# Transforms and projections of a decoder block from three split matmuls to plain float32 matmuls, with new orders on every engine

## The chip, the cores and the metric

The kernel runs on the 8 NeuronCores of one Trainium2 chip. Each core takes 4 of the 32 batches and does the whole block for them; the cores do not exchange data. A core has a TensorE (PE in the profile), which multiplies matrices from SBUF into the eight banks of PSUM, a VectorE (DVE), a ScalarE (ACT) and a GpSimd (POOL) for work on rows and elements, and a SyncE (SP), which issues the transfers here. POOL works on SBUF alone. The engines run their own queues strictly in order and wait for each other by semaphores. The metric is the device time of one execution, in microseconds, of the slowest core.

## What is computed

For each batch there are 256 rows of 256 numbers and a context of the same size. Three sublayers follow each other, each adding to the rows:

```python
x = x + attn(layernorm(x))          # spectral: unit_projection of q, k, v; bind; running sum; unbind
x = x + xattn(layernorm(x), ctx)    # 16 heads of 16, softmax over 256 keys, then Wo and gelu, two layernorms
x = x + ffn(layernorm(x))           # sigmoid(xr Wr) * (relu(xk Wk)^2 Wv), with the row before mixed in

def unit_projection(x):
    f = jnp.fft.fft(x)
    f = f / (jnp.abs(f) + EPS)
    return jnp.fft.ifft(f).real
# x_k = ifft(fft(keys) * fft(values)); s = cumsum(x_k, axis=1); out = ifft(fft(s) * conj(fft(query)))
# xattn: Kp = ctx @ Wk + bk; Vp = Kp @ Wv + bv; O = Qp + softmax(Qp Kp / 4) Vp, per head
```

All is linear between the products of spectra, so the inverse transforms inside cancel: the kernel goes from the normed rows to spectra with a weight that already holds the Fourier matrix, multiplies the spectra, sums them over the rows, and turns back once.

## The kernel before

Each core holds its 4 batches in SBUF; a batch is two tiles of 128 rows. The engines' programs are written out by hand: at the end of each engine's block stands one call after another, `spec_kv(1, 0)`, `maxima(0, 3)`, and so on (L822 to L996 for PE, L1205 to L1355 for ACT, L1620 to L1822 for DVE, L1886 to L1955 for POOL, L508 to L555 for SP), and that order is all that decides what runs when, with the semaphores. A table, BANK, says into which PSUM bank each step of each batch goes, and two more which pair of banks each head pair's scores take.

At the start, three weights of the first sublayer are freed of their row means on DVE (`row_sums_of`) and multiplied with the Fourier matrix on PE (`fold(0)` to `fold(2)`, L610). Then for each batch: `x_stats`, `x_moments`, a power on POOL and `h_norm` give the normed rows; `turn_h` transposes them on PE; `spec_kv` and `spec_q` (L629, L642) multiply them with the folded weights; ACT takes squares and a copy out (`spec_kv_out`, `spec_q_out`), forms logarithms and exponentials for 1/|f|; DVE and POOL form the complex product of key and value (`kv_real`, `kv_imag` and their sums) and scale it (`bind`); `cumsum` (L648) is a product with a triangle; `unit`, `g_real`, `g_imag` multiply the sums with the query's spectrum; `turn_g` and `inverse` (L667) turn back; `residual` adds. The second sublayer follows with `h2_norm`, `turn_h2`, `proj_q` (L679), and with `proj_k` (L696) and `proj_v` (L702) on the context. Queries and keys are then stacked by transfers into q_stack and k_stack, 16 rows of each head and part. For each of 8 head pairs `max_scores` (L709) makes scores whose row maxima DVE takes (`maxima`, L1467); the maxima go through POOL, PE, ACT and a transfer (`m_parts`, `turn_m`, `m_rows_out`, `stack_m`) back into q_stack as extra rows; `exp_scores` (L733) makes the scores again, transposed and less the maxima, ACT takes the exponential (`exps`, L1136), and `attend` (L747) multiplies with the values. `turn_on`, `proj_o` and a gelu follow, then the FFN.

Most transforms and projections are done in split form. An operand is taken apart into a high part, rounded to the fast matmul type float32r, and a low part, the rest; three matmuls, high x high, high x low and low x high, replace one float32 product (`rows_times` L574, `turned_times` L584, and `spec_kv`). The high part is written by ACT as it takes the operand out of PSUM (`h_high`, `g_high`, `h2_high`, `bound_high`, `c_high`, `weight_high`, `fold_high`), and the low part by DVE or POOL behind it (`h_low`, `g_low`, `h2_low`, `bound_low`, `c_low`, `weight_low`, `fold_low`). The FFN's products, proj_o and the folds are plain float32 matmuls on unsplit operands already (`full_rows_times`, L594). `keep_warm(n, b)` (L602) puts n matmuls on a tile of zeros into the queue, whose results nobody reads.

Of the kernel before, what the change touches and what calls it, by code (L numbers as in the profile page):

```python
# [6 lines left out]
ALU = mybir.AluOpType  # L7
# [18 lines left out]
LOWS_BY_POOL = 2  # L26
# [18 lines left out]
    "fold": (6, 1, 4),  # L45
    "turn_h": (7, 1, 7, 6),
    "spec_q": (2, 0, 5, 0),
    "cumsum": (0, 2, 0, 6),
    "turn_g": (6, 7, 1, 6),
    "inverse": (1, 1, 7, 2),  # L50
    "turn_h2": (5, 5, 5, 0),
    "proj_q": (5, 2, 2, 3),
    "turn_q": (0, 7, 3, 4),
    "proj_k": (4, 1, 4, 5),
    "proj_v": (3, 1, 4, 3),
    "turn_m": (0, 6, 7, 4),
    "sum_wo": (7,),
    "turn_on": (0, 2, 6, 5),
    "proj_o": (5, 7, 3, 7),
    "turn_h3": (1, 0, 2, 4),  # L60
    "ffn_k": (2, 4, 1, 7),
    "ffn_r": (4, 0, 0, 2),
    "ffn_v": (1, 7, 5, 3),
    "spec_kv": ((5, 1), (1, 2), (2, 0), (2, 4)),
    "turn_o": ((0, 1), (1, 1), (2, 3), (4, 2)),
    "attend": ((2, 4), (0, 6), (2, 6), (0, 7)),
}
N_PAIR = (
# [4 lines left out]
)  # L73
T_PAIR = (
# [4 lines left out]
)  # L79

def decoder_kernel(nc, x, ctx, attn_w, wq, wk, wv, wo, rows, columns, wr_t, wk_t, wv_t, dft, idft, squares, out):

    with ExitStack() as stack:
# [7 lines left out]
        wf = sb("wf", [P, 2, DC, 3, D], F32R)  # L91
        wq_sb = sb("wq_sb", [P, 2, DC, D], F32R)
        wk_sb = sb("wk_sb", [P, 2, DC, D], F32R)
        wv_sb = sb("wv_sb", [P, 2, DC, D], F32R)
        idft_sb = sb("idft_sb", [P, 2, DC, D], F32R)
        tri_r = sb("tri_r", [P, 2, P], F32R)
# [19 lines left out]
        hT = sb("hT", [P, 2, DC, S], F32R)  # L116
# [9 lines left out]
        bound_parts = sb("bound_parts", [P, 2, ST, D], F32R)  # L126
# [56 lines left out]
        tri = cut(sq_flat, DC * D, 2, P)  # L183
        wk_raw, wv_raw, idft_raw, wq_raw = (cut(late, i * DC * D, DC, D) for i in range(4))
# [1821 lines left out]
```

## Time and profile before

| | us |
|---|---|
| median of 3 runs | 188.85 (188.78 to 190.01) |
| the profiled execution | 190.41 |
| its span on the slowest core (core 4) | 188.6 |
| the spans of its eight cores | 180.1 to 188.6 |
| PE busy, float32 weights loaded beside it | 160.7 (85%), 122.9 |
| DVE busy | 147.8 (78%) |
| ACT busy | 120.3 (64%) |
| POOL busy | 98.2 (52%) |

The span runs from the first to the last instruction of a core; 1.8 us of the profiled time lie around it. Busy shares are means over the whole span. Matmuls are pipelined: a row's length in the timeline runs to the end of the last one, and the next row begins before that, so the cost of a run of matmuls in a full queue is the distance from its start to the next start. PEclk is the clock granted to PE, as a share of 2.4 GHz. A group's line names the output and the inputs by the tensors' own names; several tensors share memory and appear under the name of the first, so h_sb may be h or xr, spec may be wo, and banks is any PSUM bank.

### The profile page before, as it was taken

The page shows a single profiled execution, that of the slowest core. Times are in us where ns is not written, and L with a number is a line of the kernel's source. Part 1 is how long each engine was busy: PE and PEld are TensorE (multiplying, and loading weights), DVE is VectorE, ACT ScalarE, POOL GpSimd, SP SyncE. Part 2 cuts the span into 40 slices and gives each one's busy share as a digit, 9 for nine tenths or more (in the row PEclk, how much of TensorE's full clock was granted, in tenths as well). Part 3 has the DMA queues.
Part 4 walks back from the last instruction along what each step waited for, and adds up shares of the span by engine and source line. Part 5 has one row for each costly group of instructions (what it writes and reads, how often), then busy time and mean ns, then how long its engine had stood idle before and what let it go on. Part 6 is the DMA issues. An engine that isn't in the chain of part 4 may idle for free.

```text
span 188.6 us, 3525 instructions; the slowest of 8 cores (180.1 to 188.6 us)
## 1 busy us (share of the span) xinstructions
PE 160.7 (85%) x1176; PEld 122.9 (65%) x1176; DVE 147.8 (78%) x326; ACT 120.3 (64%) x187; POOL 98.2 (52%) x152
## 2 busy tenths in 40 slices
PE   7479988895989797886999998697999999879991
PEld 5358977684878595774575564575566457757880
DVE  0588999898679899988736797359799986999842
ACT  2046899884986857425429989209699977634430
POOL 4098965886823979861622016314384863465000
PEclk9999999999699999978559999758899999999999
DMA  4898019290029267309000599500000000000131
GB/s 121 214 288 242 16 57 148 28 156 7 2 62 160 66 104 129 38 25 153 5 0 14 145 203 191 146 0 3 0 10 0 5 3 2 0 0 0 56 111 56
DMA packets 14025, 13.99 MB, mean 74 GB/s; under 512 B 1400, under 2 KB 13240, under 8 KB 14008
## 3 DMA queue, kind: packets, MB, share of 16 engines
q1 hardware_dynamic: 14008, 13.78, 35.1%
q8 instruction: 9, 0.15, 0.4%
q14 instruction: 8, 0.07, 0.2%
HBM read 6.24 MB, written 1.05 MB: 39 GB/s over the span
## 4 chain that ended last, share of the span: by engine, by line
PE 32%; DVE 30%; issue 11%; POOL 8%; ACT 7%; DMA 5%; SPq 3%; DVEq 0%; ACTq 0%; POOLq 0%
PE banks L759 6%; PE banks L598 6%; DVE neg_max L1472 5%; PE banks L589 4%; PE banks L719 4%; PE banks L742 3%; DVE kv_odd L1494 3%; DVE x_sb L1586 3%; DMA x_sb<-in_x 3%; DVE stats L1389 3%; DMA k_stack<-k_parts 3%; PE banks L571 2%; POOL rstd L1847 2%; PE banks L806 2%; POOL h_sb L292 2%
## 5 line engine op out<-in xcount | busy, mean ns | idle before, releaser
L1472 DVE TENSOR_REDUCE neg_max<-banks 128x4 f32<-128x1024 f32 x32 | 38.1, 1216 | 11.7 <-PE banks L719 11.4
L1140 ACT ACTIVATE probs<-banks 128x1024 f32<-128x1024 f32 x32 | 31.3, 1025 | 5.8 <-PE banks L742 5.3
L719 PE MATMUL banks<-k_stack,q_stack 48*128 48x256 f32 x128 | 16.2, 351 | 4.2 <-issue 2.5
L759 PE MATMUL banks<-probs,v_sb 128*32 128x256 f32 x256 | 18.9, 421 | 0.0
L742 PE MATMUL banks<-q_stack,k_stack 51*128 51x256 f32 x128 | 14.9, 323 | 3.2 <-DVE neg_max L1472 1.5
L719 PEld LDWEIGHTS banks<-k_stack,q_stack 48*128 48x128 f32 x128 | 11.3, 225 | 8.7 <-issue 4.7
L742 PEld LDWEIGHTS banks<-q_stack,k_stack 51*128 51x128 f32 x128 | 9.9, 193 | 9.6 <-issue 3.2
L637 PE MATMUL banks<-wf,hT 128*128 128x512 f32 x48 | 13.1, 418 | 0.6 <-DVE hT L1410 0.6
L398 POOL TENSOR_TENSOR o_sb<-o_sb,heads 128x256 f32<-128x256 f32 x5 | 3.6, 729 | 15.1 <-DVE heads L1488 15.1
L759 PEld LDWEIGHTS banks<-probs,v_sb 128*32 128x32 f32 x256 | 7.2, 117 | 6.5 <-issue 2.3
L607 PE MATMUL banks<-still 128*128 128x256 bf16 x68 | 10.0, 302 | 1.0 <-DVE still L1360 1.0
L637 PEld LDWEIGHTS banks<-wf,hT 128*128 128x128 f32 x48 | 8.9, 194 | 2.8 <-DVE hT L1410 0.8
L598 PE MATMUL banks<-spec,sq 128*128 128x256 f32 x32 | 9.6, 453 | 0.7 <-ACT sq L1166 0.7
L1881 POOL TENSOR_TENSOR kv_odd<-kv_odd,half_neg 128x2 f32<-128x2 f32 x12 | 9.3, 778 | 1.5
L1876 POOL TENSOR_TENSOR kv_odd<-kv_odd,eps_sb 128x2 f32<-128x2 f32 x12 | 3.5, 293 | 11.6 <-DVE kv_odd L1502 11.5
L1847 POOL TENSOR_TENSOR rstd<-var_eps,half_neg 128x2 f32<-128x2 f32 x8 | 9.0, 1122 | 1.0
L1844 POOL TENSOR_TENSOR var_eps<-moments,eps_sb 128x2 f32<-128x2 f32 x8 | 2.0, 249 | 13.9 <-DVE moments L1398 13.8
L607 PEld LDWEIGHTS banks<-still 128*128 128x128 bf16 x68 | 7.0, 108 | 2.6 <-DVE still L1360 1.0
L589 PE MATMUL banks<-h2T,wq_sb 128*128 128x256 f32 x48 | 8.6, 345 | 0.0
L618 PE MATMUL banks<-sq,spec 128*128 128x256 f32 x24 | 5.9, 387 | 3.2 <-DVE spec L1372 3.2
L579 PE MATMUL banks<-idft_sb,gT 128*128 128x256 f32 x48 | 7.8, 321 | 0.8 <-DVE gT L1424 0.8
L806 PE MATMUL banks<-h,spec 128*128 128x256 f32 x32 | 7.7, 384 | 0.9 <-DVE h L1599 0.9
(181 smaller groups left out, 435.9 us busy)
## 6 DMA issues: line engine op xcount, KB each, us to landing
k_stack<-k_parts SPq DMA_DIRECT2D x24, 128.0 KB, 4.3
q_stack<-q_parts SPq DMA_DIRECT2D x24, 128.0 KB, 4.7
x_sb<-in_x SPq DMA_DIRECT2D x4, 256.0 KB, 6.4
cT<-in_ctx SPq DMA_DIRECT2D x4, 256.0 KB, 4.5
out_rows<-x_sb SPq DMA_DIRECT2D x4, 256.0 KB, 2.1
spec<-in_attn_w SPq DMA_DIRECT2D x3, 256.0 KB, 6.1
mag<-in_rows SPq DMA_DIRECT2D x1, 384.0 KB, 4.2
sq<-in_dft SPq DMA_DIRECT2D x1, 256.0 KB, 3.0
```

The source lines that it names most:

```text
L589: last = pe.matmul(to[:, m * S:(m + 1) * S], weight[:, other, c, m * P:(m + 1) * P], right[:, part, c], start=(m + c + part + other == 0), ...
L598: last = pe.matmul(to[:, s * D:(s + 1) * D], left[:, c, s * P:(s + 1) * P], right[:, c], start=(s == 0 and c == 0), stop=(c == DC - 1), sk ...
L607: pe.matmul(bank(b)[:, 0:2 * P].rearrange("p (a n) -> p a n", a=2), still[:], still[:].unsqueeze(1).to_broadcast([P, 2, P]), start=True, s ...
L637: last = pe.matmul(to, hT[:, part, c, s * P:(s + 1) * P], wf[:, other, c, 0:2].rearrange("p i n -> p (i n)"), start=(c + part + other == 0 ...
L719: last = pe.matmul(to[:, 512 * c + s * S:512 * c + (s + 1) * S], q_stack[here, b % R, j, s * P:(s + 1) * P], k_stack[here, b % R, j], star ...
L742: last = pe.matmul(to[:, 512 * c + s * S:512 * c + (s + 1) * S], k_stack[here, b % R, j, s * P:(s + 1) * P], q_stack[here, b % R, j], star ...
L759: last = pe.matmul(to[2 * DH * j:2 * DH * (j + 1), (g % 2) * S:(g % 2 + 1) * S], v_sb[:, b % R, s, h], probs[:, h % 8, s], start=(s == 0), ...
L806: last = pe.matmul(to[:, m * S:(m + 1) * S], wkf_sb[:, c, m * P:(m + 1) * P], xk[:, c], start=(m == 0 and c == 0), stop=(c == DC - 1), ski ...
L1140: act.activation(probs[:, 2 * (j % 4):2 * (j % 4) + 2].rearrange("p h s n -> p (h s n)"), pairs[T_PAIR[b][j]][:], ACT.Exp, scale=SOFTMAX_S ...
L1472: v.tensor_reduce(neg_max[:, b % R, :, 2 * j:2 * j + 2].rearrange("p s c -> p c s"), pairs[N_PAIR[b][j]][:].rearrange("p (c s n) -> p c s ...
L1847: pool.tensor_tensor(rstd[:, n], var_eps[:, n], half_neg[:], ALU.pow).then_inc(rstd_done[n], 1)
L1881: pool.tensor_tensor(f_rstd[:, n], f_var[:, n], half_neg[:], ALU.pow).then_inc(f_rstd_done[n], 1)
```

## The change

All split operands but those of the scores and of `proj_v` go away: wf, wq, wk, idft, hT, gT, h2T, the context and bound are kept once, as float32, and each product is one plain float32 matmul per pair of tiles. ACT's high halves become plain copies out of PSUM (`fold_out`, `h_turned_out`, `g_turned_out`, `h2_turned_out`); wq, wk, idft and the context are read where the transfer put them; the running sum reads bound itself. The low halves go away with the waits on them. The context gets two buffers in turn. Only wv keeps its split form, and k_parts and q_parts, which the scores need.

```diff
             def turned_times(to, right, weight, done):
                 for m in range(DC):
                     for c in range(DC):
-                        for part, other in PARTS:
-                            last = pe.matmul(to[:, m * S:(m + 1) * S], weight[:, other, c, m * P:(m + 1) * P],
-                                             right[:, part, c], start=(m + c + part + other == 0),
-                                             stop=(c == DC - 1 and part == LO), skip_group_check=True)
+                        last = pe.matmul(to[:, m * S:(m + 1) * S], weight[:, c, m * P:(m + 1) * P], right[:, c],
+                                         start=(m == 0 and c == 0), stop=(c == DC - 1), skip_group_check=True)
...
             def spec_kv(b, s):
-                pe.wait_ge(hT_lo, b + 1)
+                pe.wait_ge(hT_done, b + 1)
                 for c in range(DC):
-                    for part, other in PARTS:
-                        last = pe.matmul(to, hT[:, part, c, s * P:(s + 1) * P],
-                                         wf[:, other, c, 0:2].rearrange("p i n -> p (i n)"), start=(c + part + other == 0),
-                                         stop=(c == DC - 1 and part == LO), skip_group_check=True)
+                    last = pe.matmul(to, hT[:, c, s * P:(s + 1) * P], wf[:, c, 0:2].rearrange("p i n -> p (i n)"),
+                                     start=(c == 0), stop=(c == DC - 1), skip_group_check=True)
...
             def spec_q(b):
-                rows_times(bank(BANK["spec_q"][b]), hT, wf[:, :, :, 2], spec_mm)
+                full_rows_times(bank(BANK["spec_q"][b]), hT, wf[:, :, 2], spec_mm)
...
             def cumsum(b):
-                pe.wait_ge(bound_lo, b + 1)
-                for part in (HI, LO):
-                    pe.matmul(to, tri_r[:, 0], bound_parts[:, part].rearrange("p s n -> p (s n)"),
-                              start=(part == HI), stop=False, skip_group_check=True)
-                for part in (HI, LO):
-                    last = pe.matmul(to[:, D:2 * D], tri_r[:, 1], bound_parts[:, part, 0], start=False,
-                                     stop=(part == LO), skip_group_check=True)
-                last.then_inc(cumsum_mm, 1)
+                pe.wait_ge(bound_done, b + 1)
+                pe.matmul(to, tri[:, 0], bound[:].rearrange("p s n -> p (s n)"), start=True, stop=False, skip_group_check=True)
+                pe.matmul(to[:, D:2 * D], tri[:, 1], bound[:, 0], start=False, stop=True, skip_group_check=True) \
+                    .then_inc(cumsum_mm, 1)
...
-                rows_times(bank(BANK["inverse"][b]), gT, idft_sb, inverse_mm)
+                full_rows_times(bank(BANK["inverse"][b]), gT, idft_sb, inverse_mm)
...
-            def h_high(b):
+            def h_turned_out(b):
-                act.activation(flat(hT[:, HI]), bank(BANK["turn_h"][b]), ACT.Identity, bias=one[:]).then_inc(hT_hi, 1)
+                act.activation(flat(hT[:]), bank(BANK["turn_h"][b]), ACT.Identity, bias=one[:]).then_inc(hT_done, 1)
...
-        def bound_low(eng, b):
-            eng.wait_ge(bound_hi, b + 1)
-            eng.tensor_tensor(bound_parts[:, LO], bound[:], bound_parts[:, HI], ALU.subtract).then_inc(bound_lo, 1)
...
             def load_c(b):
-                need(sp, c_lo, b)
-                sp.dma_start(cT[:], ctx[b]).then_inc(c_in, 16)
+                need(sp, k_mm, b - 1)
+                sp.dma_start(cT[:, b % 2], ctx[b]).then_inc(c_in[b % 2], 16)
...
+            load_x(0)
+            load_consts()
             load_dft()
             load_aw(0)
-            load_consts()
-            load_x(0)
             load_aw(1)
```

Every engine's order and the bank tables are written anew. Between DVE and POOL these calls change hands: to DVE go h_norm(0), kv_imag(0) and (2), kv_imag_sum(1), g_imag_sum(0) and (1), unit(3), x1_plus_b1(1), add_heads(0, 0) and (2, 0), scale_on(0) and (1), difference(0) and (2), and POOL gets kv_real(0) and (3), kv_imag_sum(2), g_real(2), three g_real_sum, log_kv(1) and (3), add_heads(2, 1), scale_on(2) and add_gelu(1). Between DVE and ACT, on_norm(0), h2_norm(1) and k_squared(2) go to ACT, and on_out(1), relu_out(2) and h2_norm(2) to DVE. On SP, idft is loaded behind the stacking of the keys of batch 0. The keep_warm matmuls are 84 instead of 68.

On PE, at the start of the program: still is the tile of zeros, sq and spec hold the Fourier matrix and the weights that are folded, wf is the folded weight, hT the transposed rows. First before, then in the changed kernel.

```order
L607 MATMUL banks<-still 128x256 x26
L618 MATMUL banks<-sq,spec 128x256 x4
L607 MATMUL banks<-still 128x256 x8
L618 MATMUL banks<-sq,spec 128x256 x4
L571 MATMUL banks<-ident_sb,h_sb 128x128 x4
L618 MATMUL banks<-sq,spec 128x256 x4
L637 MATMUL banks<-wf,hT 128x512 x12
```

```order
L592 MATMUL banks<-still 128x256 x26
L558 MATMUL banks<-ident_sb,h_sb 128x128 x4
L592 MATMUL banks<-still 128x256 x21
L603 MATMUL banks<-sq,spec 128x256 x12
L621 MATMUL banks<-wf,hT 128x512 x4
L583 MATMUL banks<-wf,hT 128x256 x4
```

The transpose of batch 0's rows has come from behind the second fold to the front, with 21 keep-warm matmuls behind it, the three folds stand together, and the two products of the spectra take 4 matmuls each where the first took 12.

On PE, from the running sum of batch 2 to the first scores (g_sb is transposed by turn_g, h by turn_h2, qT by turn_q; c_parts with wk_sb is proj_k, wv_sb with k_parts proj_v; k_stack with q_stack is max_scores, four matmuls each call):

```order
L655 MATMUL banks<-bound_parts,tri_r 128x512 x2
L658 MATMUL banks<-bound_parts,tri_r 128x256 x2
L607 MATMUL banks<-still 128x256 x5
L692 MATMUL banks<-ident_sb,qT 128x128 x4
L589 MATMUL banks<-c_parts,wk_sb 128x256 x12
L607 MATMUL banks<-still 128x256 x8
L571 MATMUL banks<-ident_sb,g_sb 128x128 x4
L607 MATMUL banks<-still 128x256 x5
L571 MATMUL banks<-ident_sb,h 128x128 x4
L719 MATMUL banks<-k_stack,q_stack 128x256 x4
```

```order
L670 MATMUL banks<-ident_sb,qT 128x128 x4
L566 MATMUL banks<-wv_sb,k_parts 128x256 x12
L636 MATMUL banks<-bound,tri 128x512
L637 MATMUL banks<-bound,tri 128x256
L592 MATMUL banks<-still 128x256 x3
L697 MATMUL banks<-k_stack,q_stack 128x256 x8
L592 MATMUL banks<-still 128x256 x3
L558 MATMUL banks<-ident_sb,h 128x128 x4
L697 MATMUL banks<-k_stack,q_stack 128x256 x8
L575 MATMUL banks<-h2T,wq_sb 128x256 x4
```

The 18 keep-warm matmuls, turn_g and turn_h2 that stood between the sum and the first scores are gone from there: the scores of two head pairs follow the sum behind three keep-warm matmuls, and turn_h2(1) and proj_q(1) now stand among the scores of batch 0.

On ACT, around the first gelu (probs is the exponential of one head pair, oT a copy of attend's output, sq with one is on_out, kv_cross is on_norm, bound is here the gelu's result, mT the maxima's rows):

```order
L1140 ACTIVATE probs<-banks 128x1024 x6
L1146 ACTIVATE oT<-banks 128x512
L1004 ACT_TABLE_LOAD
L1133 ACTIVATE mT<-banks 48x256
L1146 ACTIVATE oT<-banks 128x512
L1166 ACTIVATE sq<-banks,one 128x512
L1172 ACTIVATE bound<-banks 128x512
L1001 ACT_TABLE_LOAD
L1140 ACTIVATE probs<-banks 128x1024 x5
```

```order
L1117 ACTIVATE kv_cross<-o_sb,kv_odd 128x256 x2
L1106 ACTIVATE probs<-banks 128x1024 x3
L1132 ACTIVATE sq<-banks,one 128x512
L1099 ACTIVATE mT<-banks 48x256
L1106 ACTIVATE probs<-banks 128x1024
L1112 ACTIVATE oT<-banks 128x512
L986 ACT_TABLE_LOAD
L1138 ACTIVATE bound<-banks 128x512
L983 ACT_TABLE_LOAD
L1106 ACTIVATE probs<-banks 128x1024 x5
```

on_out(0), which takes turn_on(0)'s result, stood between the table load and the gelu, behind all exponentials of batch 1; now on_norm(0) and on_out(0) stand before the last of them, and between the two table loads there is the gelu alone.

## Rows read from the trace of the kernel before

**Rows 1.** the page's busy line: busy us (share of span) xinstructions, each engine.
```profile
PE 160.7 (85%) x1176; PEld 122.9 (65%) x1176; DVE 147.8 (78%) x326; ACT 120.3 (64%) x187; POOL 98.2 (52%) x152
```

**Rows 2.** timeline marks: start us, us, engine, line, instruction [idle before].
```profile
65.20 0.50 PE L719 MATMUL banks<-k_stack,q_stack 48*128 48x256 f32 x4
...
128.89 3.91 ACT L1140 ACTIVATE probs<-banks 128x1024 f32<-128x1024 f32 x4
```

**Rows 3.** windows of core 4: busy us by engine (xinstructions), granted clock, DMA share, GB/s.
```profile
16.47:65.20 48.73, 42.50 (x276) 36.09 (x276) 43.96 (x105) 39.94 (x70) 34.26 (x43) 0.96 0.43 81
65.20:128.89 63.69, 55.84 (x466) 40.77 (x466) 47.20 (x76) 37.11 (x56) 29.88 (x46) 0.84 0.47 86
128.89:188.60 59.71, 50.84 (x374) 37.41 (x374) 48.16 (x127) 38.56 (x54) 25.36 (x49) 0.97 0.06 19
```

**Rows 4.** windows of core 0, cut at the same marks of its own timeline.
```profile
64.84:122.54 57.70, 51.12 (x466) 37.08 (x466) 47.08 (x76) 36.97 (x56) 29.81 (x46) 0.91 0.47 95
122.54:180.10 57.56, 49.14 (x374) 36.75 (x374) 47.45 (x127) 38.46 (x54) 24.73 (x49) 1.00 0.06 20
```

**Rows 5.** groups of lines: the maxima on DVE; busy us, mean ns, idle before.
```profile
L1472 DVE TENSOR_REDUCE neg_max<-banks 128x4 f32<-128x1024 f32 x32 | 38.1, 1216 | 11.7 <-PE banks L719 11.4
```

**Rows 6.** timeline of PE: split matmuls, a transpose, keep-warm, running sum, float32 in FFN.
```profile
16.47 3.02 PE L637 MATMUL banks<-wf,hT 128*128 128x512 f32 x12
19.32 1.58 PE L579 MATMUL banks<-wf,hT 128*128 128x256 f32 x12
20.74 1.58 PE L589 MATMUL banks<-c_parts,wk_sb 128*128 128x256 f32 x12
22.16 0.60 PE L571 MATMUL banks<-ident_sb,h_sb 128*128 128x128 f32 x4
22.60 1.25 PE L607 MATMUL banks<-still 128*128 128x256 bf16 x10
...
31.61 0.73 PE L655 MATMUL banks<-bound_parts,tri_r 128*128 128x512 f32 x2 [0.48 <-ACT spec L1039]
...
32.42 1.58 PE L579 MATMUL banks<-wv_sb,k_parts 128*128 128x256 f32 x12
...
180.77 1.89 PE L598 MATMUL banks<-spec,h_sb 128*128 128x256 f32 x8
182.50 1.96 PE L598 MATMUL banks<-mag,qT 128*128 128x256 f32 x8
```

**Rows 7.** groups of lines, shapes apart: some of the operations removed.
```profile
L347 DVE TENSOR_TENSOR bound_parts<-bound,bound_parts 128x512 fp32r<-128x512 f32 x4 | 3.4, 841 | 0.1
...
L1410 DVE SCALAR_TENSOR_TENSOR hT<-banks,hT 128x512 fp32r<-128x512 f32 x4 | 2.8, 688 | 0.6 <-ACT hT L1021 0.6
...
L1424 DVE TENSOR_TENSOR gT<-banks,gT 128x512 fp32r<-128x512 f32 x4 | 2.7, 681 | 0.1
...
L1064 ACT ACTIVATE bound_parts<-bound 128x512 fp32r<-128x512 f32 x4 | 2.5, 636 | 0.4 <-POOL bound L300 0.3
...
L381 DVE TENSOR_TENSOR c_parts<-cT,c_parts 128x512 fp32r<-128x512 f32 x3 | 2.5, 846 | 0.2 <-ACT c_parts L1118 0.2
...
L1382 DVE TENSOR_TENSOR wf<-banks,wf 128x512 fp32r<-128x512 f32 x3 | 2.0, 672 | 0.0
```

**Rows 8.** timeline of all engines: the start, from DMA landing to the third fold.
```profile
4.58 0.69 DVE L1365 TENSOR_REDUCE g_odd<-spec 128x2 f32<-128x512 f32 x1 [3.50 <-DMA spec<-in_attn_w]
...
8.41 0.75 DVE L1389 BATCH_NORM_STATS2 stats<-x_sb 128x6 f32<-128x256 f32 x2 [0.42 <-DMA x_sb<-in_x]
...
10.61 3.43 POOL L292 TENSOR_SCALAR h_sb<-x_sb,moments,rstd 128x256 f32<-128x256 f32 x2
...
14.65 1.89 PE L618 MATMUL banks<-sq,spec 128*128 128x256 f32 x8
```

**Rows 9.** timeline of PE around turn_on(0) and proj_o(0).
```profile
119.66 0.53 PE L719 MATMUL banks<-k_stack,q_stack 48*128 48x256 f32 x4 [2.48 <-issue]
...
123.16 3.78 PE L598 MATMUL banks<-spec,sq 128*128 128x256 f32 x8
```

More of the change, by code:

```diff
@@ L44 @@
 BANK = {
[L45 to L66, printed above, removed]
+    "fold": (4, 5, 3),
+    "turn_h": (6, 1, 3, 3),
+    "spec_q": (5, 6, 7, 7),
+    "cumsum": (4, 7, 5, 7),
+    "turn_g": (6, 4, 4, 2),
+    "inverse": (3, 6, 3, 2),
+    "turn_h2": (0, 1, 3, 6),
+    "proj_q": (0, 1, 3, 2),
+    "turn_q": (0, 7, 1, 1),
+    "proj_k": (0, 5, 4, 2),
+    "proj_v": (0, 3, 4, 1),
+    "turn_m": (1, 6, 4, 7),
+    "sum_wo": (1,),
+    "turn_on": (3, 6, 7, 6),
+    "proj_o": (0, 4, 7, 3),
+    "turn_h3": (2, 1, 7, 6),
+    "ffn_k": (2, 2, 6, 4),
+    "ffn_r": (0, 5, 0, 5),
+    "ffn_v": (7, 4, 6, 4),
+    "spec_kv": ((4, 2), (3, 2), (4, 1), (5, 2)),
+    "turn_o": ((7, 3), (6, 4), (5, 1), (1, 3)),
+    "attend": ((7, 0), (0, 2), (2, 5), (4, 5)),
 }
 N_PAIR = (
[4 rows of a table removed]
[4 rows of a table added]
 )
 T_PAIR = (
[4 rows of a table removed]
[4 rows of a table added]
 )
@@ L916, in _ @@
+            max_scores(2, 4)
+            exp_scores(1, 3)
+            attend(1, 0)
+            turn_q(3)
             max_scores(2, 5)
-            exp_scores(1, 2)
-            turn_o(0, 0)
-            turn_o(0, 1)
-            exp_scores(1, 3)
+            attend(1, 1)
             max_scores(2, 6)
+            max_scores(2, 7)
             exp_scores(1, 4)
-            attend(1, 0)
-            max_scores(2, 7)
+            proj_v(3)
             exp_scores(1, 5)
-            attend(1, 1)
+            turn_on(0)
@@ L1026, in spec_kv_out @@
                 need(act, mag_done, b)
-                need(act, patterns_set, 4 if b == 0 and s == 0 else 0)
                 act.wait_ge(spec_mm, 3 * b + s + 1)
@@ L1637, in _ @@
             x_moments(2)
-            kv_real(v, 0)
+            x_stats(3)
             squares_added(0)
-            h_low(1)
-            c_low(v, 1)
-            x_stats(3)
-            weight_low(v, 3)
             kv_real_sum(v, 0)
+            h_norm(v, 2)
+            kv_imag(v, 0)
             log_kv(v, 0)
-            h_norm(v, 2)
+            weight_low(v, )
             x_moments(3)
+            unit(v, 0)
             k_low(0)
-            unit(v, 0)
+            squares_added(1)
+            g_real(v, 0)
+            g_imag_sum(v, 0)
+            g_real_sum(v, 0)
             kv_real(v, 1)
-            bound_low(v, 0)
-            squares_added(1)
+            v_out(0)
+            kv_imag_sum(v, 1)
             kv_real_sum(v, 1)
-            h_low(2)
-            g_real(v, 0)
-            g_real_sum(v, 0)
             k_low(1)
-            log_kv(v, 1)
-            g_low(0)
             unit(v, 1)
@@ L1805, in _ @@
             centre(3)
+            difference(v, 2)
             x2_sum(3)
+            mix_k(2)
             x2_stats(3)
@@ L1900, in _ @@
-            g_imag_sum(pool, 0)
-            kv_imag(pool, 1)
-            kv_imag_sum(pool, 1)
             bind(pool, 1)
-            kv_imag(pool, 2)
             inv_std(0, 1)
             g_imag(pool, 1)
-            stack_ones(2)
-            g_imag_sum(pool, 1)
+            kv_imag_sum(pool, 2)
+            g_real_sum(pool, 1)
             bind(pool, 2)
-            g_imag(pool, 2)
+            kv_real(pool, 3)
             inv_std(1, 1)
             kv_imag(pool, 3)
-            x1_plus_b1(pool, 1)
+            g_imag(pool, 2)
@@ L1914, in _ @@
+            g_real(pool, 2)
+            g_real_sum(pool, 2)
+            log_kv(pool, 3)
             kv_imag_sum(pool, 3)
             bind(pool, 3)
+            q_low(pool, 1)
             inv_std(2, 1)
-            q_low(pool, 1)
-            unit(pool, 3)
-            c_low(pool, 3)
-            h2_low_of_copy(2)
+            m_parts(0)
             g_imag(pool, 3)
             g_imag_sum(pool, 3)
-            m_parts(0)
+            g_real_sum(pool, 3)
             q_low(pool, 2)
             x1_plus_b1(pool, 2)
+            x1_plus_b1(pool, 3)
```

610 lines of the change are left out of this document (270 added, 340 removed), and 16 rows, old and new, of tables (N_PAIR, T_PAIR).

## The prediction

> **What bounds the kernel now.** I read the page's busy line first: PE is busy 85% of the span of 188.6 us, more than any other engine [rows 1]. That is an average, so I cut the span into four stages at marks taken from the timeline [rows 2, 6]: A, from the start to the first spectrum of batch 0 at 16.47 us; B, the transforms, to the first max_scores at 65.20; C, to exps(2,0) at 128.89; D, to the end. The table of windows gives each engine's busy time in each stage [rows 3]. In B, DVE is busy 43.96 of 48.73 us, PE 42.50 and ACT 39.94: three engines are nearly full, and DVE is the fullest. In C, PE is busy 55.84 of 63.69 us, but at a mean granted clock of 0.84 [rows 3]; the clock has two levels, 1.2 and 2.4 GHz, so PE was at the lower one for about a third of the stage. Core 0, with 0.91, does the same stage in 57.70 us [rows 4]: six us of this stage are clock alone. In D, PE has 50.84 and DVE 48.16 of 59.71 us. So the reader should see that B is bound by three engines that hand work to each other, C by PE and by the maxima on DVE (32 of 1216 ns [rows 5]), and D by the chain through DVE and PE to the last row.
>
> **What a product costs in the two forms.** A run of twelve split matmuls (four products of 256 columns, three each) goes from 19.32 to 20.74 us, that is 1.42 us; the next twelve take 1.42 again, and twelve of 512 columns take 2.85 [rows 6]. A plain float32 product is two instructions in the trace. The FFN already uses it: eight of them start at 180.77 and the next eight at 182.50, so four products cost 1.73 us [rows 6]. Hence +0.31 us for each of spec_q, inverse, proj_q and proj_k of a batch. No row shows float32 with 512 columns. From below it could cost as little as the split form, 2.85; from above, twice the 256-column group, 3.46. The split form itself doubles from 1.42 to 2.85, so I take 3.46, +0.61. The running sum goes from 31.61 to 32.42, 0.81 us, in the split form [rows 6]; in plain float32 it is one product of 512 and one of 256 columns. By the group's 0.43 for 256 columns that is 0.86 + 0.43, 1.29, or +0.48. A batch then costs 4 x 0.31 + 0.61 + 0.48 = 2.33 us more on PE, four batches 9.3. The keep-warm matmuls go from 68 to 84; ten took 1.25 us [rows 6], so sixteen add 2.0. PE gets 11.3 us more work, 160.7 becomes 172.
>
> The Trainium skill (FP8 and Floating Point Precision, TensorE Precision Notes) states that true float32 takes four passes through the array. Against three split products that would be 4/3 of 1.42, or 1.89, where the row shows 1.73. By it, and two passes becoming four in the running sum, a batch would cost 3.6 us more, PE 16.6 us in all, and the time would come out some 3 us above my forecast. The row is of the same instruction, so it decides.
>
> **What is taken away.** On DVE: 3 + 4 + 4 + 4 + 3 low halves of fold, h, g, bound and c, 2.0 + 2.8 + 2.7 + 3.4 + 2.5 = 13.4 us [rows 7], and two low halves of h2, one of a weight and a copy of the triangle beside them. On ACT: four high halves of bound, 2.5 us [rows 7], four of c, three of the weights at about the same length each, and two copies of h2: about 8. POOL loses two weights, one c and two h2 halves. The calls moved between DVE and POOL nearly cancel on DVE: it takes over kv_imag(0), kv_imag(2), g_imag_sum, scale_on, difference and unit(3), and hands away kv_real, g_real(2), three g_real_sum and two log_kv. I leave about +2 there. DVE ends some 12 us lighter, ACT 7, and each batch loses five hand-overs between engines (h, bound, g, h2, c) of about 0.7 us each. These are worth something only where they are on the path, which is B. Only PE gains work; so in B PE becomes the bound, and what matters is its order.
>
> **Stage A.** Now x(0) is the sixth DMA in SP's queue, and x_stats waits for it until 8.41 us; the second DMA, aw(0), was in by 4.58 [rows 8]. As the first it should land by about 4.5. The norm of batch 0 moves from POOL, where it takes 3.43 us [rows 8], to DVE, which does the same for the other batches. The transpose of batch 0 then runs near 7 us, ahead of the folds, and fold(2), which starts at 14.65 behind that transpose [rows 8], follows the other two folds. These need the three row sums, now done in one piece on DVE behind the norm; three folds of 1.82 us (14.65 to 16.47) from about 10 us end near 15.4. A becomes 15.4 instead of 16.47, with 14.5 to 16.5 as ends.
>
> **Stage B.** PE's 42.50 us lose 26 of the keep-warm matmuls (34 become 8 in this stage), -3.2, and gain 4 x (0.61 + 0.31) for the spectra, 3 x 0.31 for proj_k, 2 x 0.31 for inverse, 0.31 for proj_q(0) and 3 x 0.48 for the sums: +7.0. One proj_v comes in (1.42) and two transposes go (0.44 each, 22.16 to 22.60 [rows 6]): +0.5. That makes 46.8 busy. PE stood idle 6.2 us in this stage, mostly for low halves that are gone; the other engines fall by 7 to 12 us and no longer set the pace. I take 47. The lower end is 43.5, the same list by the distances from start to start (a page's busy time counts the ends of matmuls that the next one covers); the upper end is 46.8 plus the old idle 6.2, or 53.
>
> **Stage C.** PE gains 0.48 + 2 x 0.31 + 3 x 0.31 + 0.31 = 2.3 for what is left of the transforms, 0.9 for two transposes that come from B, and 21 keep-warm matmuls, 2.6: +5.8. On core 0's clock that is 51.12 + 5.8 = 56.9 busy, and its idle 6.6 [rows 4] shrinks by the 2.6 that fill it: 61. The keep-warm runs stand just where PE waits for the maxima, so I expect a higher granted clock than 0.91 and take 2 us off: 59. Ends: 54 with full clock and little idle; 69.5 if the old idle, 7.9, and the low clock both stay. The proj_o(0) of before ran at the low level, 3.78 us for eight instructions, after a wait of PE [rows 9]; here turn_on(0) stands earlier and on_norm(0) is on ACT, so ACT's hole between two batches of exponentials should shrink.
>
> **Stage D.** One proj_v goes to C (-1.4), eight keep-warm matmuls come (+1.0); the FFN is untouched, DVE takes about a us more. 59.7 becomes 59.3, between core 0's 57.56 [rows 4] and 61. With A to D as 15.4 + 47 + 59 + 59.3 the span is 180.7; the profiled execution has 1.8 us around it (190.41 against 188.6), so 182.5. The median of the runs is 1.6 below the profiled one, and I set 182.
>
> **The rivals.** First, everything fits: B at 43.5, C at 54, D at 57.6 give 15.4 + 43.5 + 54 + 57.6 + 1.8, about 172. Core 0's clock speaks for it, and PE at 85% already speaks against it, since it would then be busy for nearly the whole span. Second, it is taken back: B gains, but C and D stay at 63.7 and 59.7 because maxima, exponentials and low clock set them: 15.4 + 47 + 63.7 + 59.7 + 1.8 = 187.6, no change that can be told. For it speaks that DVE's 47 us in C hardly fall. Third, slower: PE is the bound through B and C, and no idle time is filled. Then B is 53, C 69.5, and 15.4 + 53 + 69.5 + 59.7 + 1.8 is 199. It decides once less than 10 of the 14 us that PE idles in B and C are won back. For it speaks that PE is the fullest engine and the only one that gets more; against it that PE's waits in B end on the very operations that go.
>
> **How the numbers follow.** Forecast (176 to 187): 0.52. All fits, near 172: 0.14. Taken back: 0.17. Slower: 0.17. One per cent, about what can be told from no change here, puts the borders at 187.0 and 190.7. Faster gets the first two cases, with a little of the taken-back one: 0.68; within 1%: 0.16; slower: 0.16. A range of 173 to 192 leaves out some 0.07 below and 0.12 above. Its middle comes from PE's price, its width from the clock and idle time in C.
>
> **What will show it.** First spectrum near 15.4 us; first max_scores near 62, with PE waiting less than 3 us since the spectrum; eight float32 instructions of 256 columns in 1.73 us, and four of 512 in about 1.73 too; exps(2,0) near 121; a granted clock above 0.9 in C; the last stage unchanged. I would be wrong if the first max_scores were no earlier than 65, if PE were idle as long as before in B, or if the low level of the clock came back for as long in C.

## The result, and the profile after

The changed kernel takes 182.39 us in its profiled execution; its time is 0.964 [0.957, 0.971] of the kernel before. The forecast was 182.0. In part of the executions of the changed kernel (2 of 4, and all 6 when it ran again below) and of most experiments, but in none of the kernel before, some cores had a mean granted clock of only 0.80 to 0.87 and the execution took 194 to 211 us; they are left out of times and ratios, an experiment that had it every time has neither, and stages are read from the other cores unless the text says otherwise.

The page's busy line and the row of granted clocks in 40 slices, changed kernel:

```profile
PE 164.4 (91%) x1112; PEld 118.0 (65%) x1112; DVE 139.1 (77%) x307; ACT 115.5 (64%) x176; POOL 79.5 (44%) x143
...
PEclk9969999999999999999999999995799999999999
```

DVE is 8.7 us lighter than in [rows 1], ACT 4.8 and POOL 18.7; PE has 3.7 more, in a shorter span. The table of windows by the four stages of the prediction, core 6, the slowest:

```profile
0.00:19.16 19.16, 15.12 (x76) 11.90 (x76) 13.81 (x32) 4.08 (x5) 9.07 (x19) 0.91 0.70 202
19.16:63.61 44.45, 43.66 (x198) 31.17 (x197) 30.94 (x73) 34.04 (x61) 22.50 (x34) 1.00 0.50 80
63.61:119.79 56.18, 53.60 (x468) 37.10 (x467) 46.37 (x77) 39.62 (x60) 23.84 (x44) 1.00 0.50 86
119.79:180.50 60.71, 52.03 (x374) 37.79 (x374) 47.95 (x128) 37.78 (x53) 24.08 (x49) 0.94 0.09 28
```

| stage | before, core 4 | forecast | after, core 6 |
|---|---|---|---|
| A, to the first spectrum | 16.47 | 15.4 | 19.16 |
| B, to the first max_scores | 48.73 | 47 | 44.45 |
| C, to exps(2,0) | 63.69 | 59 | 56.18 |
| D, to the end | 59.71 | 59.3 | 60.71 |

Against [rows 3] the reader should see three things. B: PE is busy 98% of it, while DVE has fallen from 43.96 to 30.94. C: the granted clock is 1.00 instead of 0.84. A: it has become longer. Core 6 is the best case of it: the first spectrum starts at 19.2 to 20.5 us on the eight cores, where it started at 15.8 to 16.6. That the total came out is luck: two stages gained 5.4 us more than forecast and the other two 5.2 less.

The start, from the timeline of all engines, changed kernel, core 6 (start, duration, engine, line, instruction, idle before):

```profile
5.40 3.55 POOL L1756 MEMSET k_stack<- 128x2048 f32 x2
5.50 3.92 DVE L287 TENSOR_SCALAR h_sb<-x_sb,moments,rstd 128x256 f32<-128x256 f32 x2 [1.09 <-POOL rstd L1764]
...
9.56 1.08 PE L558 MATMUL banks<-ident_sb,h_sb 128*128 128x128 f32 x4 [3.04 <-DVE h_sb L287]
...
10.43 3.71 PE L592 MATMUL banks<-still 128*128 128x256 bf16 x21
10.45 0.69 DVE L1327 SCALAR_TENSOR_TENSOR spec<-g_odd,spec 128x512 f32<-128x512 f32 x1
...
13.98 5.35 PE L603 MATMUL banks<-sq,spec 128*128 128x256 f32 x24
```

x(0) did land early: its norm starts on DVE at 5.50, where it started at 10.61 on POOL [rows 8]. But it takes 3.92 us, and the group of this line (least, median, longest of one instruction, in ns) shows that 3.60 of it are one instruction, where 0.40 is usual. The second batch has an odd one too, two instructions in 2.10 us instead of 0.73, beside POOL's third fill (second block):

```profile
L287 DVE TENSOR_SCALAR h_sb<-x_sb,moments,rstd x8: 395/403/3597, 5.5 to 46.2; 128x256 f32<-128x256 f32 x8
```

```profile
16.35 1.80 POOL L1756 MEMSET k_stack<- 128x2048 f32 x1
16.51 2.10 DVE L287 TENSOR_SCALAR h_sb<-x_sb,moments,rstd 128x256 f32<-128x256 f32 x2 [0.44 <-POOL rstd L1764]
```

Behind the transpose, the folds wait for 21 keep-warm matmuls until 13.98, although DVE had the first weight ready at 11.14 (10.45 and 0.69).

The prices on PE, changed kernel, core 6:

```profile
19.16 3.60 PE L621 MATMUL banks<-wf,hT 128*128 128x512 f32 x8
22.59 1.89 PE L583 MATMUL banks<-wf,hT 128*128 128x256 f32 x8
24.32 0.60 PE L558 MATMUL banks<-ident_sb,h_sb 128*128 128x128 f32 x4
...
61.90 1.02 PE L636 MATMUL banks<-bound,tri 128*128 128x512 f32 x2
62.76 0.59 PE L637 MATMUL banks<-bound,tri 128*128 128x256 f32 x2
63.19 0.49 PE L592 MATMUL banks<-still 128*128 128x256 bf16 x3
```

From start to start spec_kv takes 3.43 us, spec_q 1.73 and the running sum 1.29.

### The profile page after: what moved, and what is told of

Same layout as the page of the kernel before. It is cut to its first block, busy times and chain, and to the rows that moved or that the text cites. A ratio compares the mean times of both kernels' runs of the same rounds, so it can differ in the third digit from the quotient of the medians.

```text
span 180.5 us, 3355 instructions; the slowest of 8 cores (177.7 to 180.5 us)
## 1 busy us (share of the span) xinstructions
PE 164.4 (91%) x1112; PEld 118.0 (65%) x1112; DVE 139.1 (77%) x307; ACT 115.5 (64%) x176; POOL 79.5 (44%) x143
## 4 chain that ended last, share of the span: by engine, by line
PE 62%; DVE 16%; ACT 9%; issue 6%; POOL 4%; DMA 1%; DVEq 0%; ACTq 0%; POOLq 0%
PE banks L583 15%; PE banks L737 8%; PE banks L575 7%; PE banks L621 7%; ACT probs L1106 4%; PE banks L697 4%; PE banks L558 4%; PE banks L720 3%; PE banks L603 3%; DVE kv_odd L1430 3%; PE banks L592 2%; PE banks L566 2%; DVE h_sb L287 2%; PE banks L784 2%; DVE neg_max L1408 2%
## 5 line engine op out<-in xcount | busy, mean ns | idle before, releaser
L697 PE MATMUL banks<-k_stack,q_stack 48*128 48x256 f32 x128 | 14.8, 325 | 1.3 <-ACT probs L1106 0.6
L592 PE MATMUL banks<-still 128*128 128x256 bf16 x84 | 14.8, 337 | 1.0 <-DVE still L1315 1.0
L697 PEld LDWEIGHTS banks<-k_stack,q_stack 48*128 48x128 f32 x128 | 9.7, 193 | 8.2 <-issue 4.6
L592 PEld LDWEIGHTS banks<-still 128*128 128x128 bf16 x84 | 9.8, 122 | 4.4 <-DVE still L1315 1.0
L1363 DVE SCALAR_TENSOR_TENSOR mag<-sq 128x762 f32<-128x762 f32 x4 | 3.9, 968 | 7.8 <-ACT sq L1017 7.8
L1789 POOL TENSOR_TENSOR kv_odd<-kv_odd,eps_sb 128x2 f32<-128x2 f32 x12 | 3.1, 259 | 14.8 <-DVE kv_odd L1438 14.6
L294 POOL TENSOR_TENSOR bound<-kv,inv 128x508 f32<-128x508 f32 x4 | 5.7, 1432 | 7.8 <-ACT inv L1039 7.2
L621 PEld LDWEIGHTS banks<-wf,hT 128*128 128x128 f32 x32 | 5.8, 190 | 4.9 <-issue 4.8
L287 DVE TENSOR_SCALAR h_sb<-x_sb,moments,rstd 128x256 f32<-128x256 f32 x8 | 7.5, 973 | 1.5 <-POOL rstd L1764 1.5
L583 PE MATMUL banks<-spec,sq 128*128 128x256 f32 x32 | 7.8, 388 | 0.4 <-ACT sq L1132 0.4
L1112 ACT ACTIVATE oT<-banks 128x512 f32<-128x512 f32 x8 | 4.9, 607 | 5.2 <-PE banks L737 5.2
L373 POOL TENSOR_TENSOR q_parts<-qT,q_parts 128x512 fp32r<-128x512 f32 x3 | 3.8, 1273 | 9.7 <-ACT q_parts L1066 9.7
```

The source lines that it names most:

```text
L287: last = eng.tensor_scalar(to[:, s], tile[:, s], moments[:, n, s, 0:1], rstd[:, n, s:s + 1], ALU.subtract, ALU.mult)
L583: last = pe.matmul(to[:, s * D:(s + 1) * D], left[:, c, s * P:(s + 1) * P], right[:, c], start=(s == 0 and c == 0), stop=(c == DC - 1), sk ...
L592: pe.matmul(bank(b)[:, 0:2 * P].rearrange("p (a n) -> p a n", a=2), still[:], still[:].unsqueeze(1).to_broadcast([P, 2, P]), start=True, s ...
L621: last = pe.matmul(to, hT[:, c, s * P:(s + 1) * P], wf[:, c, 0:2].rearrange("p i n -> p (i n)"), start=(c == 0), stop=(c == DC - 1), skip_ ...
L697: last = pe.matmul(to[:, 512 * c + s * S:512 * c + (s + 1) * S], q_stack[here, b % R, j, s * P:(s + 1) * P], k_stack[here, b % R, j], star ...
```

## The experiments

**The start: what holds the norm, and what the keep-warm run costs.** Two edits, apart and together.

```diff
             inv_std(0, 0)
+            pool.wait_ge(h_done, 1)
             stack_ones(0)
             stack_ones(1)
-            inv_std(1, 0)
             stack_ones(2)
+            inv_std(1, 0)
```

> The changed kernel with POOL's three fills of k_stack (1.80 us each) held back until DVE has written the norm of batch 0, and done in one piece. In the changed kernel the first of DVE's two subtract-and-scale instructions takes 3.60 us, from 5.50, beside two fills that run from 5.40 to 8.95; elsewhere one takes 0.40. Theory (the fill holds the DVE instruction up): both take 0.8 us together, turn_h(0) starts near 6.5 instead of 9.56, the 21 keep-warm matmuls end near 10.4, the folds follow, and the first spectrum starts at 15.6 to 16.2 instead of 19.16; if the 3 us pass to the end, the time is near 179.5. Rival (the instruction is slow for a reason of its own, such as the transfers then landing in SBUF): it still takes 3.6 us, the first spectrum stays at 19.2 and the time at 182.4.

Timeline of core 0:

```profile
6.07 0.73 DVE L287 TENSOR_SCALAR h_sb<-x_sb,moments,rstd 128x256 f32<-128x256 f32 x2 [1.09 <-POOL rstd L1764]
...
6.87 5.37 POOL L1756 MEMSET k_stack<- 128x2048 f32 x3 [0.83 <-DVE h_sb L287]
...
9.08 0.69 DVE L1320 TENSOR_REDUCE g_odd<-spec 128x2 f32<-128x512 f32 x1 [2.09 <-DMA spec<-in_attn_w]
...
10.91 5.66 PE L603 MATMUL banks<-sq,spec 128*128 128x256 f32 x24 [1.04 <-DVE spec L1327]
```

The two instructions take 0.73 us, here and on the seven other cores, and the first spectrum starts at 16.39 (20.31 on the same core of the changed kernel): the fill held them. Over the eight cores it starts at 15.7 to 17.6, 16.6 in the mean, where the changed kernel has 19.95; only one core lies in the range of the theory. The run gives no time; the granted clock in A is 0.98 to 0.99. Row sums at 9.08 take the usual 0.69 beside the same fills.

```diff
             turn_h(0)
-            keep_warm(21, 7)
+            keep_warm(8, 7)
```

> The changed kernel with 8 instead of 21 keep-warm matmuls behind turn_h(0). Theory (the keep-warm run stands in the way): the folds no longer wait for the end of that run at 13.98 but for the cleaned weights, at about 11.1, 12.7 and 14.2 on DVE, so the third ends near 16.0 and the first spectrum starts at 16.0 to 16.5 instead of 19.16; time near 179.5. Rival (PE needs the run to keep its clock): the folds run at the lower level, 3 to 3.5 us each, and the first spectrum starts no earlier than 18.5.

The time is 0.952 [0.943, 0.961] of before, an interval that overlaps that of the changed kernel. The first spectrum starts at 17.6 to 19.4 us on the eight cores, 18.3 in the mean, 1.6 earlier than with the 21. On core 0, with 18.01, the folds start with DVE's first weight, and then half of their time is at the lower level of the clock; windows of core 0 from the first fold to the first spectrum:

```profile
11.31:14.80 3.49, 3.49 (x10) 2.87 (x11) 3.35 (x8) 1.01 (x3) 0.00 (x0) 0.58 1.03 344
14.80:18.01 3.21, 3.21 (x17) 2.83 (x16) 2.54 (x7) 2.06 (x3) 2.47 (x3) 1.00 0.76 248
```

The granted clock is 0.58 in the first window, for the most part the lower level of 1.2 GHz, after PE had idled 4.14 us for the held norm and done 8 short keep-warm matmuls. The folds take 6.70 us, against 5.18 in the changed kernel; on three other cores they take 5.3 to 5.4. So the long run did stand in the way, and on most cores part of what its removal gives goes back into slower folds: half of each theory.

> Both edits: fills behind the norm, and 8 keep-warm matmuls. Theory: each of the two alone leaves the other as the second-longest way to the folds, so the gains do not add. The row means start once the first weight has landed, at about 8.5, three pieces of 1.55 us on DVE end near 13.2, and the third fold ends near 15: first spectrum at 14.8 to 15.3, 0.8 to 1.2 us ahead of either edit alone; time 178.5. If the gains added, it would start near 13.

With both edits the first spectrum starts at 15.18 on core 2 (17.6 on cores 3 and 6, 16.5 on core 7), and the time is 0.948 [0.941, 0.956] of before. The forecast of 14.8 to 15.3 held on one core of four; their mean, 16.7, is no earlier than the 16.6 with the fills moved alone, so the gain of 0.8 to 1.2 us over either edit did not come. This run shows the hold a second time, with another instruction: DVE's copy of the identity takes 1.82 us instead of 0.21, from 6.54, beside fills from 6.47.

```profile
6.47 5.37 POOL L1756 MEMSET k_stack<- 128x2048 f32 x3 [0.83 <-DVE h_sb L287]
6.54 1.82 DVE L1332 CAST ident_bf<-ident_sb 128x128 bf16<-128x128 f32 x1
```

**The form without the orders.** The call lists and bank tables of the kernel before, with the new definitions:

```diff
-            h_high(1)
+            h_turned_out(1)
...
-            h_low(1)
```

The same is done to the calls for fold, g and h2; those for c, bound and three of the weights go away.

> The change's form alone: plain float32 products and unsplit operands, with every engine's order, the transfers' order and the bank tables as before; the calls that wrote high halves take out the whole operand in the same place, the calls for low halves are left out. PE gets 9.3 us more by the rows, DVE about 14 less, ACT about 7 less. Theory (the hand-overs of low halves were on the path, so the form itself gives the gain): the first max_scores comes 1.5 to 3.5 us earlier than before, B 45 to 47 us, the later stages stay, and the time is 184.5 to 187. Rival (the gain is in the new orders, the form alone costs PE time): B is as long as before or longer, 48.7 to 52, and the time 189 to 194.

The run gives no time, and the answer rests on four cores of the profiled execution: on cores 0, 1, 6 and 7 the spans are 183.5 to 188.5 us, where those of before were 180.1 to 188.6. Windows of core 0, B and C:

```profile
15.85:64.94 49.09, 46.32 (x219) 32.98 (x217) 35.46 (x84) 36.53 (x64) 31.69 (x40) 1.00 0.43 81
64.94:124.01 59.07, 54.93 (x443) 37.36 (x442) 45.84 (x73) 35.05 (x52) 25.34 (x43) 0.88 0.51 93
```

The same of the kernel before on its core 2, where the clock in B is 1.00 too:

```profile
16.62:64.40 47.78, 41.21 (x276) 34.84 (x275) 43.94 (x105) 39.81 (x70) 34.21 (x43) 1.00 0.44 80
64.40:123.95 59.55, 51.37 (x466) 37.02 (x466) 47.10 (x76) 36.96 (x57) 29.81 (x46) 0.91 0.48 92
```

The theory falls. PE has 5.1 us more work in B and 3.8 us less idle time (6.6 becomes 2.8), DVE 8.5 us less work, and B is 1.3 us longer, not shorter (49.1 on all four cores). The form does not quite pay back its own price; the gain of the changed kernel needs its orders, with the calls that changed hands and the bank tables, which were put back together here. Whether these would gain as much with the split form was not tried.

**Is it only the keep-warm of the old order?** The five calls of keep_warm between the first spectrum and the first max_scores, 34 matmuls, are left out of the form alone.

> The run with the form alone (orders as before), without the 34 keep-warm matmuls that it has between the first spectrum and the first max_scores; ten of them took 1.25 us, so 4.2 us of PE time go. In the form alone B took 49.1 us with PE busy for 46.3. Theory (with the form alone PE is already the bound in B, and what the orders of before cost there is mostly keep-warm): B falls by 3.5 to 4.2, to 45 to 45.6. Rival (the old order has waits of its own, which the keep-warm only fills): B falls by less than 1.5, to 47.6 or more, and PE's granted clock in B falls below 1.00. In C nothing is changed, 59 to 65 in either case.

The second running sum starts at 45.04 on core 0, 28.39 us behind the first spectrum at 16.65; with the keep-warm it was 44.23 less 15.85, 28.38. So leaving out the ten in between bought nothing, and PE waits in their place. The whole of B can only be compared with core 2 of the form alone, at a mean granted clock of 0.94 in both: PE is busy 4.0 us less (48.77 to 44.75) and B 0.1 shorter (51.71 to 51.57). So far as that comparison goes the rival holds: in the old order PE waits for hand-overs, and keep-warm fills the waits.

**Is PE the bound in B of the changed kernel?** spec_q is issued twice.

> The changed kernel with the four products of spec_q issued twice in each batch (the second run writes the same result over the first): 1.73 us of PE work more per batch, all four before the first max_scores, nothing else changed. Theory (PE is the bound in B: it is busy 43.66 of 44.45 us there): B grows by all four, 6.9 us, to 51 to 51.6, C and D stay, and the time is 189 to 190. Rival (B is set by the chain of hand-overs, a busy PE only follows it): at least half of it is absorbed and B stays below 48.

Window B of core 0:

```profile
19.29:70.64 51.35, 50.56 (x229) 37.25 (x227) 31.84 (x73) 33.93 (x61) 23.42 (x34) 1.00 0.46 74
```

51.35 against 44.43 on the same core: 6.92 us for 6.92 us of work, with C (55.73) no longer than before; its one time is 189.35. The theory holds to the last tenth.

**C: keep-warm or the place of on_out(0)?** First without the 21 keep-warm matmuls of C.

> The changed kernel without the 21 keep-warm matmuls between the first max_scores and exps(2,0). C takes 55.7 to 56.2 us at a granted clock of 1.00 there. Theory (they hold the clock): it falls to 0.90 to 0.95 in C as in the kernel before, and C is no shorter: 56 to 60 us. Rival (they only cost PE time): the clock stays at 1.00 and C is 2 to 2.6 us shorter, 53.5.

Window C of core 0:

```profile
64.23:119.88 55.65, 51.36 (x446) 35.27 (x446) 46.26 (x77) 39.35 (x60) 23.42 (x44) 1.00 0.50 86
```

Here PE is busy 2.2 us less, the clock stays 1.00, and C is 55.65 us, where the changed kernel has 56.12 on this core; cores 2, 6 and 7 take 57.02, 56.04 and 55.89, also at 1.00. On cores 1 and 3 it is otherwise: C takes 57.36 and 58.15 us at a granted clock of 0.97. Window C of core 1, and inverse(2) there, in front of which keep-warm matmuls stood:

```profile
63.58:120.94 57.36, 52.97 (x447) 36.38 (x446) 46.30 (x77) 39.59 (x59) 23.67 (x44) 0.97 0.48 85
```

```profile
71.41 3.61 PE L583 MATMUL banks<-idft_sb,gT 128*128 128x256 f32 x8 [0.51 <-ACT gT L1044]
```

After two waits of PE of 0.49 and 0.51 us it runs at the lower level and takes 3.61 us, where the changed kernel has 1.96; core 0, with waits of 0.38 and 0.51, keeps the clock. Over the six cores C is 56.7 in the mean, against 55.9 on the eight of the changed kernel, and its one time is 184.33. The rival falls: taking the matmuls out shortens C nowhere by 2 us. The theory holds in part: they hold the clock on some cores, and there C is longer without them.

```diff
             exps(1, 6)
-            on_out(0)
             m_rows_out(2)
             exps(1, 7)
             values_out(1, 1)
             gelu_tables()
+            on_out(0)
             gelu_out(0)
```

> The changed kernel with on_out(0) back in its old place on ScalarE, between the gelu's table load and the gelu, behind the last exponential and the values of batch 1. Theory (its early place shortens ScalarE's hole before exps(2,0), which is 5.9 us in the changed kernel and 13.3 before): proj_o(0), which waits for it, starts 2 to 3 us later, exps(2,0) moves by as much, C is 57.5 to 59.5 us and the granted clock in C falls below 1.00. Rival (the hole is set by attend(1,3) and the maxima): C stays at 55.7 to 56.2.

Window C and, from the timeline of PE, the last scores and proj_o(0), core 0:

```profile
63.51:123.19 59.68, 55.11 (x468) 38.36 (x467) 46.14 (x76) 39.62 (x60) 23.41 (x44) 0.97 0.43 81
```

```profile
114.95 0.50 PE L697 MATMUL banks<-k_stack,q_stack 48*128 48x256 f32 x4
117.89 3.19 PE L583 MATMUL banks<-spec,sq 128*128 128x256 f32 x8 [2.44 <-ACT sq L1132]
```

C is 3.6 us longer on core 0 (58.0 to 60.6 on others), and its executions take 185.3 to 187.2 us instead of 182.4 to 182.8. PE waits 2.44 us, and then proj_o(0) takes 3.19 us, where it takes 1.99 in the changed kernel: the pattern of [rows 9], where it took 3.78. The theory holds, but for the clock on cores 1, 2 and 6: it stays at 1.00 there, and C takes 58.0 to 58.6, so the wait alone costs over 2 us and the clock adds to it on the others.

**One place of the orders alone.** In the kernel with the form alone, max_scores(0, 0) and (0, 1) move ahead, on DVE their maxima go ahead of h2_norm(1) and residual(2), and 13 keep-warm matmuls are left out.

```diff
             proj_k(2)
-            keep_warm(8, 3)
+            max_scores(0, 0)
+            max_scores(0, 1)
             turn_g(2)
-            keep_warm(5, 3)
             turn_h2(1)
-            max_scores(0, 0)
             inverse(2)
             proj_q(1)
-            max_scores(0, 1)
```

> The run with the form alone (orders as before) and one place of the orders changed towards the new ones: max_scores(0, 0) and (0, 1) stand right behind proj_k(2) on PE, ahead of turn_g(2), turn_h2(1), inverse(2) and proj_q(1), their maxima ahead of h2_norm(1) and residual(2) on DVE, and 13 keep-warm matmuls there are left out. In the form alone the first spectrum is 49.1 us ahead of the first max_scores, and 108.2 us ahead of exps(2,0) on core 0 (106.4 before, 100.6 in the changed kernel). Theory (the early start of the maxima is what the new order of PE gains in B): the first max_scores comes 3 to 4 us earlier, B 45 to 46, and exps(2,0) follows by 2 to 4 us, 104 to 106 from the first spectrum. Rival (it only moves work past the mark; the later chain is set elsewhere): B is as short, but exps(2,0) stays 107 to 109 us from the first spectrum.

Windows B and C of core 6:

```profile
16.28:63.92 47.64, 43.91 (x199) 30.82 (x197) 34.03 (x81) 35.13 (x62) 30.62 (x39) 1.00 0.42 80
63.92:131.45 67.53, 58.45 (x450) 40.12 (x450) 46.86 (x75) 36.21 (x55) 26.46 (x44) 0.85 0.44 85
```

B is 1.5 us shorter, and exps(2,0) comes 115.2 us behind the first spectrum instead of 108.7 on this core of the form alone: worse than either theory. The run gives no time. What it cost is seen at inverse(2) and proj_q(1) on PE, here and in the form alone:

```profile
70.04 3.78 PE L583 MATMUL banks<-idft_sb,gT 128*128 128x256 f32 x8 [2.07 <-DVE neg_max L1402]
73.62 2.34 PE L575 MATMUL banks<-h2T,wq_sb 128*128 128x256 f32 x8
```

```profile
67.73 1.99 PE L583 MATMUL banks<-idft_sb,gT 128*128 128x256 f32 x8
69.56 1.89 PE L575 MATMUL banks<-h2T,wq_sb 128*128 128x256 f32 x8
```

From the first spectrum proj_q(1) starts at 57.3 us instead of 51.4 (69.56 less 18.20), and the queries of batch 1 come 6 us late. Some 2 us of this are h2_norm(1), which stands behind the first maxima on DVE; 2.07 are a wait of PE for the second maxima in front of inverse(2); and 1.8 are the lower level of the clock, at which inverse(2) then runs. One piece of the new order in the old one loses more than it gains; how much of that is the move and how much the old bank table and the keep-warm left out, the run does not tell apart.

**The start mended.** Both edits of the start, ScalarE's table load in front, and the eight keep-warm matmuls of B left out.

> The changed kernel with all that the runs on its start found: POOL's three fills of k_stack behind the norm of batch 0, 8 instead of 21 keep-warm matmuls behind turn_h(0), ScalarE's table load at the front, and the eight keep-warm matmuls ahead of cumsum(0) and of the first max_scores left out. Theory: first spectrum at 15 to 17.6 as with the first two edits alone, and B, where PE is the bound, shorter by the eight, 1.0 us, 43.4; C and D unchanged; 178.5 to 180. Rival (in B the keep-warm only fills waits for bound and for the scores): B stays at 44.4 to 44.8, time 180 to 180.5.

Its times are 179.96 to 181.66 us, 0.949 [0.944, 0.954] of before. Windows A and B of core 1:

```profile
0.00:15.99 15.99, 12.03 (x62) 9.44 (x63) 8.17 (x27) 3.17 (x4) 9.02 (x18) 1.00 0.85 225
15.99:60.15 44.16, 42.86 (x190) 30.40 (x189) 32.44 (x79) 33.45 (x60) 22.26 (x34) 1.00 0.52 87
```

The first spectrum starts at 15.4 to 18.5 us on the eight cores. In B PE is busy 0.8 us less on each of them, but B takes 44.1 to 44.6, against 44.4 to 44.5 in the changed kernel; core 1, with 0.3 less, is among the best. So most of the 0.8 does not arrive: here too the keep-warm filled waits, much as the rival had it. It beats the changed kernel (0.964) by ratio, though in another series of runs, and is level with the two edits of the start alone (0.948).

> The changed kernel itself, beside the others of this call on the same chip: 182.4 to 182.8 us, stages of 19 to 20.5, 44.4, 56 and 58 to 60.7 us.

The stages repeat: 19.39, 44.47, 55.77 and 59.6 us on core 5. The run gives no time to set beside that of the start mended.

## Why the prediction was right in sum and wrong in parts

**The price.** Right for 256 columns (1.73) and the running sum (1.29), near for 512 (3.43 against 3.46). The Trainium skill (FP8 and Floating Point Precision, TensorE Precision Notes) gives true float32 four passes; taken as four thirds of the split form that would have made 1.89 and 3.80 of the first two, and the trace does not agree with this ratio. Whether the product takes four passes, no run here shows. The sum on PE was too high all the same: 10.1 us more busy time in B and C were forecast, and from core 2 before (41.21 and 51.37, shown beside the form alone) to core 6 after (97.26 together) it is 4.7. A part of this is the clock and not the work: C of core 2 ran at 0.91, C of the changed kernel at 1.00, and in B the forecast started from core 4's 42.50 at 0.96.

**Stage A** is the step that failed, and its sign with it: 19.16 instead of 15.4. The working took DVE's norm at its usual length and put the transpose near 7 us. It did not look at what POOL does meanwhile: without the norm, POOL starts its fills at once, and the DVE instruction takes 3.2 us longer beside them (3.60 against 0.40). That this is the fill is shown by moving it. The 21 keep-warm matmuls were in PE's sum, but not in front of the folds where they stand; they hold the folds back 2.8 us, from 11.14 to 13.98, and 1.6 of it come back in the mean when 13 of them go. The Trainium skill (SBUF — State Buffer, SBUF: two separate sides) tells of one pair of ports that DVE and GpSimd share, held for a whole instruction. The trace agrees for the subtract-and-scale (3.60 us) and the copy (1.82), and row sums were not held (0.69).

**Stage B** came out shorter, 44.45 (44.4 to 44.5 on the eight cores, where it was 47.8 to 48.7), near the lower end of 43.5 that was worked out by distances from start to start; the 47 came from busy times, which count the ends of matmuls that the next one covers. That PE becomes the bound is shown for work that is added: 6.92 us of it cost 6.92. Work taken away does not come back in the same way: 0.8 us of keep-warm gave 0.4 at best. And the reason given for its idle time was wrong. "Mostly for low halves that are gone": in the kernel before, core 4, the waits of PE in B that the trace marks sum to 6.0 us, and those that end on low halves, of g (L1424) and h (L1410), make 1.4. The largest is for the normed rows of the second sublayer (each line: us in total, times, longest):

```profile
PE banks L571 <- ACT h L1082: 2.1, 1, 2.1
PE banks L571 <- POOL g_sb L377: 0.8, 1, 0.8
PE banks L579 <- DVE gT L1424: 0.8, 2, 0.6
PE banks L571 <- DVE h L292: 0.8, 1, 0.8
PE banks L637 <- DVE hT L1410: 0.6, 1, 0.6
```

With the low halves gone and the old orders, B was 49.1, and PE still waited wherever keep-warm was taken out. By PE's rows the changed kernel has 26 fewer keep-warm matmuls there, 3.2 us, and 2.0 us less idle time than the form alone. It is the new orders that make these waits unnecessary; which engine's, the runs do not say. The old order of one engine with the new ones of the others was not tried.

**Stage C**, 56.18 for 59 (55.7 to 56.2 on the eight cores, where it was 57.7 to 63.7): the higher clock came, 1.00, and the smaller hole too, 5.9 us between exponentials where it was 13.2. The hole was a right reason: 3.6 us when on_out(0) goes back. The keep-warm was a right one by less than half: 2 us were taken off for it, and without it C is 0.8 us longer in the mean, with the lower level on two of six cores and none on the others.

**Stage D**, 60.71 for 59.3, is a matter of the clock on single cores. On core 6 the granted clock is 0.52, near the lower level, from 122.0 to 128.2, after two waits of PE of 0.45 and 0.18 us. On cores 0, 1, 5 and 7, where the clock of D is 1.00, it takes 58.0 to 58.6; on cores 2, 3 and 4, with 0.96 to 0.97, 59.5 to 59.7. Core 0 has the same waits and keeps the clock, so what sends it down on one core and not on another stays open.

**The rivals.** Slower (199) needed the idle time of B and C to stay; it fell from 14 to 3.4 us. Taken back (187.6) rested on C staying at 63.7. Everything fits (172) was nearer than the forecast in B, missed C by 2.2 us (54), as the forecast did by 2.8, and missed A and D.

## What to carry to other kernels

A form that moves work from loaded engines to PE is worth what its orders make of it: here the form alone gave nothing that its cores show, and one piece of the new order alone lost. When an instruction is moved to another engine, look at what its old engine does in the time that comes free, and whether that stands in the way of the new one. Idle time of PE says neither that keep-warm work in it is needed nor that taking it out brings anything: in B it could go for nothing, in C its going cost some cores the clock, so all cores have to be read. The way to tell a bound is to add known work and see how much of it arrives.

## What was not expected of the hardware

A DVE subtract-and-scale of 128x256 float32 took 3.60 us beside two POOL fills of 1.80, and 0.40 in batches where no fill ran; a DVE copy of 128x128 took 1.82 beside one and 0.21 elsewhere. How long the hold lasts is not fixed: with the three fills in one piece behind the norm, on the eight cores, the copy took 0.22 or 0.23 us on three, where it began 0.1 us before the fills, 1.78 and 1.88 on two, and 3.27 to 3.67 on three: it ended with the first fill or with the second. On the other side, DVE's reductions, products and three-operand instructions took their usual 0.16 to 0.69 us beside the same fills.
